# Flamingo block with experts: attention chain cut in two steps, row maximum transposed onto all partitions

## What was changed

The batch's chain is spread over one more step: a step forms the similarity and the softmax of batch s, transposes the softmax and multiplies it with the context for batch s - 1, and forms the products with W_qv for batch s - 2. Everything behind it (packing, the front of a tile, the first units) is one step later, and `xb` and `eT` get a third buffer. The column of row maxima is transposed as a broadcast operand, so that it lands on all 128 partitions, and `batt` is computed on all of them; its two-matmul spread and its split go, and hc is divided by the sum afterwards. The logits of the gate move from `bank_s` to `bank_r`. Small weights are loaded by ScalarE's queue instead of SyncE's. The splits of W_qv and of the expert weights, on VectorE before, go to ScalarE and GpSimd. GpSimd's `rstd2` of a tile moves from the head of its step to the step before, ahead of the last place.

```diff
-    LAST = B + 2
+    LAST = B + 3
     STEPS = range(-2, LAST + 1)
-    front = {last_batch(t) + 2: t for t in range(NT)}
+    front = {last_batch(t) + 3: t for t in range(NT)}
     group_end = {sum(GROUPS[:g + 1]) - 1: g for g in range(len(GROUPS))}
 ...
         t, u = divmod(n, UNITS)
-        gated = last_batch(group_start[group_of[t]] + GROUPS[group_of[t]] - 1) + 2
 ...
-    group_end_steps = {last_batch(t) + 2: g for t, g in group_end.items()}
 ...
+    pair_of = {b - 2: b for b in range(0, B, 2)}
+    group_end_steps = {last_batch(t) + 3: g for t, g in group_end.items()}
+    wexp_splits = {1: (0,), 2: (1,), 3: (2,), 4: (3,)}
 ...
-        m_nmax = sb("m_nmax", [1, B])
-        batt = sb("batt", [1, L])
-        batt_sum = sb("batt_sum", [1, B])
-        batt_rinv = sb("batt_rinv", [1, B])
-        batt_hi = sb("batt_hi", [1, L], F32R)
-        batt_lo = sb("batt_lo", [1, L], F32R)
-        one_row = sb("one_row", [1, P], F32R)
+        m_nmax = sb("m_nmax", [P, B])
+        batt = sb("batt", [P, L])
 ...
-with nc.allow_non_contiguous_dma("small weights as columns"):
 ...
-    sp.dma_start(wsim_cols[:, :], w_sim.rearrange("(j q) -> q j", q=P)).then_inc(s_wsim, 16)
-    load_c(0)
 ...
+load_x(0)
 ...
-    if has(s - 1):
-        repack(s - 1)
-    for u in {0: (0,), 1: (1,), 2: (2, 3)}.get(s, ()):
+    if has(s - 2):
+        repack(s - 2)
+    for u in {0: (0,), 1: (1,), 2: (2,), 3: (3,)}.get(s, ()):
 ...
 for s in STEPS:
 ...
-        wait(pe, s_idx, sum(1 for f_ in front if f_ < s))
 ...
     if has(s - 1):
         b = s - 1
+        pe.wait_ge(s_a, b + 1)
+        wait(pe, s_aT, b)
+        wait(pe, s_hT, sum(1 for f_ in front if f_ < s))
+        for i in range(CT):
+            mm = pe.transpose(bank_t[0:SP, i * L:(i + 1) * L], a_norm[:, i * SP:(i + 1) * SP], ident[0:L, 0:L])
+        mm.then_inc(s_aT_tr, 1)
+        pe.wait_ge(s_m, b + 1)
+        wait(pe, s_batt, b)
+        wait(pe, s_idx, sum(1 for f_ in front if f_ < s))
+        pe.transpose(bank_r[:, 0:L], m[:, b:b + 1].to_broadcast([L, P]), ident[0:L, 0:L]).then_inc(s_mT_tr, 1)
+    if has(s - 2):
+        b = s - 2
 ...
-    if has(s):
-        pe.wait_ge(s_a, s + 1)
 ...
-        pe.wait_ge(s_m, s + 1)
-        wait(pe, s_hc, s)
-        pe.transpose(bank_r[0:1, 0:L], m[:, s:s + 1], ident[0:L, 0:L]).then_inc(s_mT_tr, 1)
 ...
+    if has(s - 2):
 ...
-    if has(s):
-        pe.wait_ge(s_aT, s + 1)
-        pe.wait_ge(s_c[s % 2], 16 * (s // 2 + 1))
-        wait(pe, s_hq_lo, s)
+    if has(s - 1):
+        b = s - 1
+        pe.wait_ge(s_aT, b + 1)
+        pe.wait_ge(s_c[b % 2], 16 * (b // 2 + 1))
+        wait(pe, s_hq_lo, b)
 ...
-    if has(s):
-        pe.wait_ge(s_batt_lo, s + 1)
-        pe.matmul(bank_r[:, BB_COL:BB_COL + L], one_row[0:1, :], batt_hi[0:1, :], start=True, stop=False)
-        pe.matmul(bank_r[:, BB_COL:BB_COL + L], one_row[0:1, :], batt_lo[0:1, :], start=False, stop=True).then_inc(s_bb, 1)
     if t >= 0:
         pe.wait_ge(s_hT, t + 1)
-        pe.wait_ge(s_exp, min(s + 1, B))
+        wait(pe, s_idx, t)
+        pe.wait_ge(s_batt, min(s, B))
 ...
-            mm = pe.matmul(bank_s[:, 0:E], hT[t % 2][:, k, :], wg[:, k, :], start=k == 0, stop=k == KD - 1)
+            mm = pe.matmul(bank_r[:, LG_COL:LG_COL + E], hT[t % 2][:, k, :], wg[:, k, :], start=k == 0, stop=k == KD - 1)
 ...
+with nc.allow_non_contiguous_dma("small weights as columns"):
+    act.dma_start(wsim_cols[:, :], w_sim.rearrange("(j q) -> q j", q=P)).then_inc(s_wsim, 16)
+    act.dma_start(gates[:, 0:1], g_xattn.partition_broadcast(P)).then_inc(s_small, 16)
 ...
 for s in STEPS:
     t = front.get(s, -1)
+    if has(s - 1):
+        b = s - 1
+        act.wait_ge(s_aT_tr, b + 1)
+        wait(act, s_av, b)
+        act.copy(aT[:, :, :], bank_t[0:SP, 0:CT * L].rearrange("q (t l) -> q t l", t=CT)).then_inc(s_aT, 1)
     if has(s):
         act.wait_ge(s_nmax, s + 1)
+        wait(act, s_a, s)
         act.activation(a_exp[:, :], bank_s[0:L, 0:S], ACT.Exp, bias=nmax[:, s:s + 1],
                        accum_out=a_sum[:, s:s + 1]).then_inc(s_exp, 1)
+    if s == 0:
+        act.wait_ge(s_small, 16 * 6)
+        act.activation(tg[:, :], gates[:, :], ACT.Tanh).then_inc(s_tanh, 1)
+    if has(s - 1):
+        b = s - 1
+        act.wait_ge(s_m_nmax, b + 1)
+        wait(act, s_hc_sum, b)
+        act.activation(batt[:, :], bank_r[:, 0:L], ACT.Exp, bias=m_nmax[:, b:b + 1],
+                       accum_out=batt_sum[:, b:b + 1]).then_inc(s_batt, 1)
+    if has(s):
         act.wait_ge(s_rinv, s + 1)
         wait(act, s_aT_tr, s)
         act.activation(a_norm[:, :], a_exp[:, :], ACT.Copy, scale=a_rinv[:, s:s + 1]).then_inc(s_a, 1)
-        act.wait_ge(s_aT_tr, s + 1)
-        wait(act, s_av, s)
 ...
-    if has(s):
-        act.wait_ge(s_m_nmax, s + 1)
-        wait(act, s_batt_lo, s)
-        act.activation(batt[0:1, :], bank_r[0:1, 0:L], ACT.Exp, bias=m_nmax[0:1, s:s + 1],
-                       accum_out=batt_sum[0:1, s:s + 1]).then_inc(s_batt, 1)
+    if s == 1:
+        act.wait_ge(s_wqv, 16)
+        act.copy(wqv_hi[:, :, :], wqv[:, KD:3 * KD, :]).then_inc(s_wqv_split, 1)
     slot(s, 0)
-    if has(s):
-        act.wait_ge(s_av, s + 1)
-        wait(act, s_qv, s)
+    if has(s - 1):
+        b = s - 1
+        act.wait_ge(s_av, b + 1)
+        wait(act, s_qv, b)
         act.copy(hq_hi[:, :, :], bank_h[:, 0:KD * L].rearrange("q (k l) -> q k l", k=KD)).then_inc(s_hq_hi, 1)
     if t >= 0:
 ...
-        act.copy(eT[b % 2][:, :, :], bank_e[:, 0:KD * L].rearrange("q (k l) -> q k l", k=KD)).then_inc(s_eT, 1)
+        wait(act, s_f, b - 2)
+        wait(act, s_hc_sum, b - 2)
+        wait(act, s_qv, b - 2)
 ...
-    if has(s):
-        act.wait_ge(s_f, s + 1)
-        wait(act, s_qv, s)
+    if has(s - 1):
+        act.wait_ge(s_f, s)
+        wait(act, s_qv, s - 1)
         act.copy(f_hi[:, :, :], f[:, :, :]).then_inc(s_f_hi, 1)
 ...
+def sum_w1(b):
+    dve.wait_ge(s_e, b + 1)
+    dve.tensor_tensor_reduce(s1_junk[:, :], e[b % 3][:, :], w1_rows[:, :], 1.0, 0.0, ALU.mult, ALU.add,
 ...
 for s in STEPS:
     t = front.get(s, -1)
     if has(s):
         dve.wait_ge(s_sim, s + 1)
         dve.tensor_reduce(nmax[:, s:s + 1], bank_s[0:L, 0:S], AX.X, ALU.max, negate=True).then_inc(s_nmax, 1)
+    if has(s - 1):
+        dve.wait_ge(s_mT_tr, s)
+        dve.tensor_reduce(m_nmax[:, s - 1:s], bank_r[:, 0:L], AX.X, ALU.max, negate=True).then_inc(s_m_nmax, 1)
+    if s == 0:
+        stats_pair(2)
+        dve.wait_ge(s_small, 16 * 6)
+        sum_w1(0)
     if has(s):
-        dve.wait_ge(s_exp, s + 1)
-        dve.reciprocal(a_rinv[:, s:s + 1], a_sum[:, s:s + 1]).then_inc(s_rinv, 1)
         dve.wait_ge(s_nmax, s + 1)
-        if s == 0:
-            dve.wait_ge(s_small, 16 * 6)
         dve.wait_ge(s_s1, s + 1)
         dve.tensor_scalar(m[:, s:s + 1], s1[:, s:s + 1], nmax[:, s:s + 1], bsim[:, 0:1],
                           ALU.subtract, ALU.add).then_inc(s_m, 1)
+        dve.wait_ge(s_exp, s + 1)
+        dve.reciprocal(a_rinv[:, s:s + 1], a_sum[:, s:s + 1]).then_inc(s_rinv, 1)
+    if s == 0:
+        shift_pair(2)
     if t >= 0:
         dve.wait_ge(s_rstd2, t + 1)
 ...
-    if s % 2 == 0 and has(s + 2):
-        stats_pair(s + 2)
     if has(s - 1):
         b = s - 1
+        dve.wait_ge(s_batt, b + 1)
+        dve.reciprocal(batt_rinv[:, b:b + 1], batt_sum[:, b:b + 1]).then_inc(s_batt_rinv, 1)
+        for k in range(KD):
+            ins = dve.tensor_tensor_reduce(hc_junk[:, k, :], eT[b % 3][:, k, :], batt[:, :], 1.0, 0.0,
+                                           ALU.mult, ALU.add, hc_sum[:, b, k:k + 1])
+        ins.then_inc(s_hc_sum, 1)
+        dve.wait_ge(s_batt_rinv, b + 1)
+        dve.wait_ge(s_hc_sum, b + 1)
+        dve.tensor_scalar(hc[:, b, :], hc_sum[:, b, :], batt_rinv[:, b:b + 1], None, ALU.mult).then_inc(s_hc, 1)
+    slot(s, 0)
+    if s in pair_of and s != 0:
+        stats_pair(pair_of[s])
+    if has(s - 2):
+        b = s - 2
         dve.wait_ge(s_qv, b + 1)
         dve.wait_ge(s_xb, b + 1)
-        dve.scalar_tensor_tensor(out=x2[b % XR][:, :], in0=bank_q[0:L, 0:D], scalar=tg[0:L, 0:1], in1=xb[b % 2][:, :],
+        dve.scalar_tensor_tensor(out=x2[b % XR][:, :], in0=bank_q[0:L, 0:D], scalar=tg[0:L, 0:1], in1=xb[b % 3][:, :],
 ...
-    if has(s):
-        dve.wait_ge(s_mT_tr, s + 1)
-        dve.tensor_reduce(m_nmax[0:1, s:s + 1], bank_r[0:1, 0:L], AX.X, ALU.max, negate=True).then_inc(s_m_nmax, 1)
-    if has(s):
-        dve.wait_ge(s_batt, s + 1)
-        dve.reciprocal(batt_rinv[0:1, s:s + 1], batt_sum[0:1, s:s + 1]).then_inc(s_batt_rinv, 1)
-        dve.wait_ge(s_batt_rinv, s + 1)
-        wait(dve, s_bb, s)
-        dve.tensor_scalar(batt_hi[0:1, :], batt[0:1, :], batt_rinv[0:1, s:s + 1], None,
-                          ALU.mult).then_inc(s_batt_hi, 1)
-        dve.wait_ge(s_batt_hi, s + 1)
-        dve.scalar_tensor_tensor(out=batt_lo[0:1, :], in0=batt[0:1, :], scalar=batt_rinv[0:1, s:s + 1],
```

(177 more changed lines are left out.)

18 lines of the change are left out of this document (2 added, 16 removed).

## What the kernel has to compute

```python
def block(x, c, g_xattn, g_ffn, w_sim, b_sim, W_qv, b_qv, Wg, We):
    e = layernorm(x)                                  # [B, 112, 256]
    w1, w2, w3 = split(w_sim, 3)
    Sim = (e @ w1)[:, :, None] + (c @ w2)[:, None, :] + einsum('bid,bjd->bij', e * w3, c) + b_sim
    hq = softmax(Sim, axis=2) @ c                     # attention over the context
    batt = softmax(max(Sim, axis=2), axis=1)          # one weight for each of the 112 rows
    hc = einsum('bi,bid->bd', batt, e)[:, None, :]
    x = x + tanh(g_xattn) * (concat([e, hq, e * hq, e * hc]) @ W_qv + b_qv)
    h = layernorm(x)                                  # then 2 of 8 experts, weighted
    top_w, top_idx = top_k(softmax(h @ Wg), 2)
    top_w = top_w / (sum(top_w) + 1e-9)
    return x + tanh(g_ffn) * sum(take(h @ We, top_idx) * top_w)
```

## The kernel as it stood

| what | before |
|---|---|
| time, median of 3 (lowest to highest) | 421.71 us (421.16 to 424.77) |
| time of the profiled execution | 423.19 us |
| its span | 421.4 us |
| PE busy | 387.4 us (92%) |
| DVE busy | 304.7 us (72%) |
| ACT busy | 211.1 us (50%) |
| POOL busy | 211.8 us (50%) |

### Its profile

How to read it: one execution, slowest core, us unless ns; L and a number is a source line. 1 busy time by engine, 2 the same in 40 slices (tenths; PEclk the granted TensorE clock), 3 DMA queues, 4 the chain that set the end, 5 groups by cost and what they waited for, 6 DMA issues and landing times.

```text
span 421.4 us, 7503 instructions
## 1 busy us (share of the span) xinstructions
PE 387.4 (92%) x2120; PEld 313.7 (74%) x2120; DVE 304.7 (72%) x1126; ACT 211.1 (50%) x596; POOL 211.8 (50%) x279
## 2 busy tenths in 40 slices
PE   3587769989999999999999999999999989999976
PEld 1466648878888877878887888888878877888865
DVE  1557686878776687877868678778886687876564
ACT  2434445555556445555554555555555535553431
POOL 1201225453754566365553576474754466464674
PEclk9998899989999999999999999999999999999999
DMA  6735522333323323323332333333233323200000
GB/s 159 249 97 170 172 72 62 105 99 95 117 77 99 96 83 108 109 74 100 100 96 79 93 101 105 108 104 94 90 95 85 99 72 97 62 23 26 23 23 29
DMA packets 30457, 39.47 MB, mean 94 GB/s; under 512 B 4176, under 2 KB 26416, under 8 KB 30416
## 3 DMA queue, kind: packets, MB, share of 16 engines
q1 hardware_dynamic: 30416, 38.99, 31.1%
HBM read 31.63 MB, written 3.67 MB: 84 GB/s over the span
## 4 chain that ended last, share of the span: by engine, by line
PE 73%; DVE 15%; issue 4%; ACT 3%; POOL 2%; DMA 1%; SPq 1%; ACTq 0%; DVEq 0%; POOLq 0%
PE bank_m L362 31%; PE bank_h L438 9%; PE bank_q L362 9%; PE bank_s L397 7%; PE bank_q L430 6%; PE bank_t L420 3%; PE bank_s L467 3%; DVE wp L708 2%; DMA wg<-in_L_ffn_Wg 1%; PE bank_r L459 1%; PE bank_t L446 1%; DVE wexp_lo L732 1%; PE bank_e L454 1%; DVE nmax L631 1%; DVE h L644 1%
## 5 line engine op out<-in xcount | busy, mean ns | idle before, releaser
L362 PE MATMUL bank_m<-wexp_hi,hT_hi 128*128 128x512 f32 x224 | 93.6, 418 | 0.4 <-ACT o_act L484 0.4
L484 ACT ACTIVATE o_act<-bank_m,w 128x256 f32<-128x256 f32 x162 | 66.8, 463 | 45.2 <-PE bank_m L362 45.1
L362 PE MATMUL bank_m<-wexp_lo,hT_hi 128*128 128x512 f32 x224 | 88.4, 395 | 0.0
L362 PE MATMUL bank_m<-wexp_hi,hT_lo 128*128 128x512 f32 x224 | 88.3, 394 | 0.0
L753 POOL TENSOR_TENSOR o_pair<-o_act 128x512 f32<-128x512 f32 x27 | 36.6, 1355 | 42.9 <-ACT o_act L484 42.6
L438 PEld LDWEIGHTS bank_h<-aT,c_in 125*128 125x128 f32 x384 | 52.5, 208 | 3.1 <-ACT aT L499 0.8
L397 PE MATMUL bank_s<-cT,qT 128*112 128x375 f32 x128 | 49.4, 510 | 5.0 <-DVE top_idx L701 2.6
L438 PE MATMUL bank_h<-aT,c_in 125*128 125x112 f32 x384 | 52.2, 290 | 0.3 <-ACT aT L499 0.3
L744 POOL TENSOR_TENSOR f_lo<-f,f_hi 128x224 fp32r<-128x224 f32 x32 | 21.8, 682 | 60.9 <-ACT f_hi L532 60.9
L708 DVE SCALAR_TENSOR_TENSOR wp<-wqv,hc 128x256 f32<-128x256 f32 x64 | 50.9, 835 | 0.2
L362 PEld LDWEIGHTS bank_m<-wexp_lo,hT_hi 128*128 128x128 f32 x224 | 42.1, 188 | 10.1
(11 more groups left out here) (94 smaller groups left out, 859.7 us busy)
## 6 DMA issues: line engine op xcount, KB each, us to landing
cT<-in_ctx_t SPq DMA_DIRECT2D x32, 375.0 KB, 3.2
c_in<-in_ctx SPq DMA_DIRECT2D x32, 375.0 KB
x_in<-in_x SPq DMA_DIRECT2D x32, 112.0 KB, 2.2
out_x<-xt SPq DMA_DIRECT2D x28, 128.0 KB, 2.7
wexp<-in_L_ffn_We SPq DMA_DIRECT2D x8, 256.0 KB, 3.6
wqv<-in_L_xattn_W_qv SPq DMA_DIRECT2D x1, 1024.0 KB, 7.8
xt<-x SPq DMA_DIRECT2D x8, 112.0 KB, 2.2
xt<-x SPq DMA_DIRECT2D x8, 96.0 KB, 2.1
```

The source lines that it names most:

```text
L362: mm = pe.matmul(dst, lhs[a], rhs[b], start=first and n == 0, stop=last and n == 2)
L484: ins = act.activation(o_act[t % 2][:, 2 * (u - 1) + j, :], bank_m[n % 2][:, j * D:(j + 1) * D], ACT.Copy, scale=w8[:, t, 2 * u + j:2 * u ...
```

## Expected

TensorE was taken to bound the kernel, with chains between engines setting the pace in fill and drain. The terms 9 + 6 + 5 + 3.5 made 23.5 us less, so 398 us, range 388 to 410 us.

## On the chip

Run time went down by 3.9%.

The kernel after takes 405.70 us (median of 4; 404.76 to 408.54) against 423.24 us (median of 4; 421.16 to 425.54) for the kernel before on the same chip. The ratio is 0.9614 with a 95% interval of [0.9553, 0.9676]: 3.9% faster. The profiled execution took 406.41 us, its span is 404.6 us, 16.8 us shorter than before.

What follows compares the result with a forecast made beforehand.

Steps and rivals of the forecast that it cites:

- two matmuls of batt gone: Each of 32 steps: removing the two matmuls that spread batch weights over partitions saves 0.28 us a step, 9 us.
- waits for a_norm and batt_lo gone: From 60 to 370 us: TensorE's waits of 4.8 us for a_norm and 1.9 us for batt_lo go, saving 6 us.
- fill, with the extra batch done by then: Fill, up to 60 us: shorter steps of 7 to 8 us, the extra batch and earlier small loads give 5 us.
- drain, idle time of TensorE: Last 21.4 us: rstd of the last tile ahead of the last place saves 3.5 of 5.8 us idle.
- the strongest way to lose: In-order ScalarE and VectorE: reordered waits stall each step 0.8 us, fill and drain 10 us longer; 448 us; slower 0.04.

## Afterwards

### Why the prediction was right within its range, and where its steps missed

The forecast was 398 us, 23.5 us less; the chip took 405.7 us, within the range of 388 to 410 us, and the profiled span shrank by 16.8 us. The direction and the main mechanism were right. The sizes of the terms were not, and it is partly luck that they missed in both directions. By the profiled spans:

| term of the forecast | forecast, us | measured, us |
|---|---|---|
| two matmuls of batt gone (9) and waits for a_norm and batt_lo gone (6) | 15 | 7.6 (tile 0 to tile 21) |
| fill, with the extra batch done by then | 5 | 8.1 (2.4 before the first unit, 5.7 less TensorE work behind the start of tile 21) |
| drain, idle time of TensorE | 3.5 | 1.1 |

Of the 5.7 us, 1.2 us come from the two matmuls being gone in the last steps too.

**The main cause** is the deeper pipeline. With the row maximum left as it was before (batt on one partition, spread by two matmuls in their old place) and all else as changed, the kernel ran at 0.9698 of the time before, and its span of 407.6 us is 13.8 of the 16.8 us shorter. Between the first unit of tile 0 and that of tile 21, TensorE's idle time fell from 9.1 to 2.3 us and the stretch from 298.8 to 289.5 us; behind it, 4.7 us were gained. The forecast that the waits for a_norm and batt_lo fall away, worth 6 us, held in that kernel. It also has the small loads, the splits and the tile's rstd one place earlier. Putting the loads back, or the splits, changed nothing that the runs can tell (ratios of 0.9620 and 0.9558, against 0.9614); the earlier rstd was not tried by itself.

**The term that failed: 9 us for the two matmuls that spread batt.** The forecast took 0.28 us of TensorE in each of 32 steps as time of the kernel. TensorE's own time did go, and more of it: with the new row maximum its busy time from tile 0 to tile 21 is 9.8 us lower (287.3 to 277.5), 0.39 us in each of the 25 steps there. But waiting took its place. With the hc sums and wp behind the expert index in both kernels the idle time rose by 8.5 us (2.3 to 10.8), so the stretch got only 1.2 us shorter. As the change has them, ahead of the first and second place, it rose to 13.7 us, and the stretch is 1.7 us longer than with the old row maximum (291.2 and 289.5 us). Who is waited for is seen from 60 to 360 us: with the deeper pipeline alone TensorE waits 0.7 us for read-outs of the expert banks, in the kernel after 7.0 us for VectorE's (xt) and 5.6 us for ScalarE's (o_act). The chain of work that ended last lies on TensorE for 80% of the span in the first and for 44% in the second. VectorE's work did not shrink in step: with the hc sums late its busy time over the run fell by only 6.0 us (312.8 to 306.8). The two splits of batt went, but the sums for hc take 451 ns on average where they took 264, and a scaling of 426 ns came; in the kernel after it is 382 and 285 ns. The row maximum alone, put on the kernel before, even made that kernel 1.1% slower, with 14.0 us of waits for top_idx where there were 1.7.

In the deeper pipeline the new row maximum, with the hc sums and wp late, has 0.9522 against 0.9698. But 3.7 of the 5.9 us between the two spans lie before the first unit, where the kernel with the old row maximum waits 3.57 us for top_idx, as it holds the gate's logits in the bank of the similarity. The move of the logits and the removal of the matmuls were not tried apart.

**The order on VectorE took another part.** The change puts hc ahead of the first expert place and wp ahead of f. With both moved back behind the index, tile 0 to tile 21 takes 288.3 us instead of 291.2; two kernels that differ from the kernel after only in loads or splits take 289.8 and 290.0 us, so the order costs some 1.5 to 2.9 us. The measured ratios are 0.9522 and 0.9614, and their intervals just touch. Instructions of the kernel after show a path, in order of time:

```profile
318.65 0.80 DVE L670 CUSTOM_DVE_ANT_0 hc_junk<-eT,batt 128x112 f32<-128x112 f32 x1
...
319.76 0.50 DVE L675 TENSOR_SCALAR hc<-hc_sum,batt_rinv 128x2 f32<-128x2 f32 x1
...
322.08 0.17 DVE L585 TENSOR_SCALAR veps<-mv 112x2 f32<-112x2 f32 x1
...
322.33 0.71 POOL L773 TENSOR_TENSOR rstd<-veps,neghalf 112x2 f32<-112x2 f32 x1 [2.09 <-DVE veps L585]
...
323.67 0.87 DVE L694 SCALAR_TENSOR_TENSOR wp<-wqv,hc 128x256 f32<-128x256 f32 x2
...
325.22 0.38 ACT L542 CAST f_hi<-f 128x224 fp32r<-128x224 f32 x1 [1.66 <-DVE f L704]
325.51 1.56 ACT L472 ACTIVATE o_act<-bank_m,w 128x256 f32<-128x256 f32 x4
...
326.39 0.50 PE L352 MATMUL bank_m<-wexp_hi,hT_hi 128*128 128x512 f32 x1 [0.76 <-ACT o_act L472]
```

VectorE works almost without a gap here. Its hc sums and their scaling stand ahead of a read-out and of the statistics that end in veps, and GpSimd stands idle for 2.09 us until veps is there. VectorE then waits only 0.42 us for rstd. After that come wp, the row sum and f; ScalarE has waited 1.66 us for f and reads out its unit only behind f_hi; TensorE waits 0.76 us for that read-out.

The forecast named this as the strongest way to lose, at 0.8 us in each of 32 steps. It happened at a small part of that size. With hc and wp late, 8.6 us of waits for the read-outs stay, and what they come from was not tried.

**The fill was right in mechanism and undersized.** Steps of 7 to 8 us and the sixth at 48 us were forecast; they last 7.5 to 9.0 us, and it began at 48.48 us. The first unit starts just 2.4 us earlier than before, but at every tile one more batch of the attention is done. This comes back when the attention ends: before, two similarities are still to come after tile 21 starts, afterwards one. From there to the end TensorE is busy for 54.7 us instead of 60.4, and for 55.9 us with the deeper pipeline alone, so 4.5 us of this are the pipeline's. The 2.4 us before the first unit are less certain: with the deeper pipeline alone it starts at 56.6 us, no earlier than before (56.4), and in the kernels that differ from the kernel after only in loads or splits at 52.4 and 55.4 us.

**The drain was right in mechanism, at a third of its size.** The forecast had GpSimd's rstd of the last tile, one place earlier, give back 3.5 of the 5.8 us in which TensorE idles in the last 21.4 us. Only 2.4 of the 5.8 us were a wait for it; 3.3 us lie behind TensorE's last matmul, in both kernels. That wait is gone. Here are the transposes of the last tile's h, before and after:

```profile
404.56 0.44 PE L446 MATMUL bank_t<-ident,h 128*128 128x128 f32 x2 [2.42 <-DVE h L644]
```

```profile
388.86 0.38 PE L437 MATMUL bank_t<-ident,h 128*128 128x128 f32 x2
```

But 1.4 us of waits for VectorE's read-outs came, so 1.0 us stays. GpSimd's additions of the places before and hT_lo still stand ahead of rstd. From the chain of the kernel after, in order of time:

```profile
385.00 0.73 POOL xt L765
...
386.39 0.56 POOL rstd L794
...
386.97 0.41 DVE h L661
...
387.45 1.10 DVE top_pair L615
...
388.58 0.17 DVE gate_den L617
...
390.87 0.49 DVE xt L573
...
391.41 1.68 PE bank_m L352 x6
```

The gate of the tile, seven small VectorE instructions, stands ahead of the unit's read-out until 390.3 us. `top_pair` alone, one element for each partition, takes 1.17 us here, where it took 0.15 us for the last tile in the kernel before.

In the middle, then, 9.8 us of TensorE work really went, and waiting took its place.

### What to carry to other kernels

When the busiest engine is at 97%, taking work off it pays only as far as the engines it works with have slack in the same step: ask what it will wait for next, and look whether the change leaves their work shorter too. Parts of a change need not add up: the leaner treatment of the row maximum alone made the short pipeline 1.1% slower, while the deeper pipeline alone made it 3.0% faster and the whole change 3.9%. And a pipeline that is one stage deeper also pays at its end: the batch that it worked ahead in the fill is missing from the tail, here 4.5 us of TensorE work.

### What the runs showed of the hardware

A VectorE instruction with two operands in SBUF can be held up while GpSimd works; with one of them in PSUM it was not. The hc sum, 128x112, with batt in PSUM (before) and in SBUF (after), durations as least, median and most:

```profile
L694 DVE CUSTOM_DVE_ANT_0 hc_junk<-eT,bank_r x64: 249/264/273, 19.5 to 385.4; 128x112 f32<-128x112 f32 x64
```

```profile
L670 DVE CUSTOM_DVE_ANT_0 hc_junk<-eT,batt x64: 249/267/1230, 21.4 to 362.3; 128x112 f32<-128x112 f32 x64
```

The medians agree, and the spread is all on the side of SBUF. It is not the new place that does it: in the kernel before with only the row maximum changed, the sums stand behind the second place as before and take 261, 272 and 805 ns. A long one stands beside a GpSimd addition, in order of time:

```profile
238.21 0.74 POOL L765 TENSOR_TENSOR xt<-xt,o_pair 128x256 f32<-128x256 f32 x1
238.27 0.80 DVE L670 CUSTOM_DVE_ANT_0 hc_junk<-eT,batt 128x112 f32<-128x112 f32 x1
```

The Trainium skill, in "SBUF — State Buffer", section "SBUF: two separate sides", says that a VectorE instruction with two SBUF inputs and a GpSimd instruction that reads SBUF need the same port pair, which is a lock for the whole instruction, so that the later one blocks. This case's traces agree: 273 ns at most with an operand in PSUM, up to 1230 ns with both in SBUF. It also works for the change: wp, with two SBUF operands before and after, falls from 835 to 586 ns on average. Its place among VectorE's instructions is not what did it, as with wp back behind the expert index it takes 590 ns; which GpSimd instructions it no longer meets was not read.

ScalarE's table load moved from 0.73 us to 4.93 us, behind its seven DMA issues, and the first e from 5.16 to 6.23 us; with the seven issues put back on SyncE's queue they are at 0.73 and 5.14 us. So a queue that is lent out for early loads can delay the owner's first instruction, here by 1.1 us.
